# A recommendation tower on one core: the first unit selects from unsplit tables, and loads and layers change places

### Which function is being tuned?

```
e = stack([tbl_t[ids[:, t]] for t in range(26)], axis=1)         # 2048 x 26 x 128
sd = einsum('bfd,bd->bf', e, dense)                              # dense with each field
ss = einsum('bfd,bgd->bfg', e, e)                                # field with field
pairs = ss[:, iu, ju]                                            # 325 above the diagonal
h = concatenate([dense, sd, pairs, dense], axis=1)               # 2048 x 607
h = maximum(h @ W_top1 + b_top1, 0)                              # 512
h = maximum(h @ W_top2 + b_top2, 0)                              # 256
y = h @ W_top3                                                   # 2048 x 1
```

### What was edited?

In the first unit, only tables 1, 3, 5 and 7 (of the nine) are split before their selection; the other five are selected in one fp32 product from the table as it was loaded, and split afterwards, for the later units. All nine raw tables now have rooms of their own (three in `gram`, six in `eT`). The weights' loads and x of units 2 and 3 move from the start of the queue to behind the return of tile 0, and the sum w1d to step 3. Of the seven pieces of unit 6 that stood in the last slot of step 16, four now stand in slots 3 to 6 of step 15.

```diff
@@ -43,6 +43,11 @@
 LOTS = [list(range(n, min(n + 4, NG))) for n in range(0, NG, 4)]
 NL = len(LOTS)
 
+SPLIT_FIRST = [1, 3, 5, 7]
+SPLIT_ORDER = SPLIT_FIRST + [k for k in range(NS) if k not in SPLIT_FIRST]
 SLOTS = 8
 LOT_AT = {0: 0, 2: 1, 3: 2, 5: 3, 6: 4}
 PART = 4
@@ -83,8 +88,10 @@
     for _p, _at in enumerate([(3, 4), (3, 6), (4, 0), (4, 2), (4, 4), (4, 6), (5, 0)]):
         PIECE_AT.setdefault((2 * _u + _at[0], _at[1]), []).append((_u, _p))
 
-for _p in range(PIECES):
-    PIECE_AT.setdefault((TILES, SLOTS - 1), []).append((UNITS - 2, _p))
+for _p, _at in enumerate([(TILES - 1, 3), (TILES - 1, 4), (TILES - 1, 5), (TILES - 1, 6)] + [(TILES, SLOTS - 1)] * 3):
+    PIECE_AT.setdefault(_at, []).append((UNITS - 2, _p))
 
 def job_columns(job):
@@ -175,9 +182,10 @@
 
-        RAWS = 6
-        raws = [eT[:, 2:4, :, :, :].rearrange("p t q i f -> p (t q i f)")[:, k * CELLS * P:(k + 1) * CELLS * P]
-                for k in range(RAWS)]
+        rooms = [flat[:, k * CELLS * P:(k + 1) * CELLS * P] for flat, count in (
+                     (gram[:, :, :, :, :].rearrange("p b i g q -> p (b i g q)"), 3),
+                     (eT[:, 2:4, :, :, :].rearrange("p t q i f -> p (t q i f)"), 6)) for k in range(count)]
+        raws = [rooms[SPLIT_ORDER.index(k)] for k in range(NS)]
         w1x = h1T[:, :, :].rearrange("p c s -> p (c s)").rearrange("p (h n) -> p h n", h=2)
 
         turned = [pb(f"turned{i}", [P, 4, P]) for i in range(2)]
@@ -240,13 +248,9 @@
                   .then_inc(spread_in[i % IDS_RING], 16)
 
             def load_table(k):
-                if k >= RAWS:
-                    sp.wait_ge(table_hi_ready, k - RAWS + 1)
-                    sp.wait_ge(table_lo_ready, k - RAWS + 1)
-                raw = raws[k % RAWS]
                 flat = tables[SELECTED[k]].rearrange("(p c) d -> p (c d)", p=CP)
-                sp.dma_start(raw[0:112, :], flat[0:112, :]).then_inc(raw_in[k], 16)
-                sp.dma_start(raw[112:CP, :], flat[112:CP, :]).then_inc(raw_in[k], 16)
+                sp.dma_start(raws[k][0:112, :], flat[0:112, :]).then_inc(raw_in[k], 16)
+                sp.dma_start(raws[k][112:CP, :], flat[112:CP, :]).then_inc(raw_in[k], 16)
 
             def load_x(u):
                 if u >= X_RING:
@@ -276,33 +280,31 @@
                       .then_inc(pairs_in[T % 4], 16)
 
             sp.dma_start(ids[:, :, :], ids_cols).then_inc(ids_in, 16)
-            load_spread(0)
-            load_table(0)
-            load_spread(1)
-            load_table(1)
-            load_spread(2)
-            load_spread(3)
-            load_table(2)
+            for k in range(4):
+                load_spread(k)
+                load_table(k)
             load_x(0)
-            for k in range(3, NS):
+            load_table(4)
+            for k in range(5, NS):
+                load_spread(k - 1)
                 load_table(k)
-                load_spread(k + 1)
+            load_spread(NS - 1)
             load_x(1)
-            load_spread(NS + 1)
-            load_spread(NS + 2)
...
-            load_x(2)
-            load_x(3)
+            for k in range(3):
+                load_spread(NS + k)
+            def load_weights():
+                sp.dma_start(w1x[:, 0, :], W_top1[0:P, :]).then_inc(w_in, 16)
+                sp.dma_start(w1x[:, 1, :], W_top1[P + PAIRS:2 * P + PAIRS, :]).then_inc(w_in, 16)
+                sp.dma_start(w1p[0:PC, :, :], W_top1[P:P + PAIRS, :].rearrange("(c p) n -> p c n", p=PC))\
+                  .then_inc(w_in, 16)
...
 
             for s in range(1, TILES + 1):
                 if s % 2 == 1 and X_RING <= (s + 3) // 2 < UNITS:
@@ -318,6 +320,10 @@
                             load_spread(NS * (u + 1) + k)
                 store(s - 1)
                 bring_back(s - 1)
+                if s == 1:
+                    load_x(2)
+                    load_x(3)
+                    load_weights()
 
             sp.wait_ge(layer_out, PIECES * JOBS)
             sp.dma_start(out_v, y_all[:, :]).then_inc(out_done, 16)
@@ -366,9 +372,9 @@
                 made.then_inc(parts_made, 1)
 
             def lower_part(k):
-                dve.wait_ge(table_hi_ready, k + 1)
+                dve.wait_ge(table_hi_ready, SPLIT_ORDER.index(k) + 1)
                 nc.vector.tensor_tensor(table_lo[0:CP, k, :, :].rearrange("p c d -> p (c d)"),
-                                        raws[k % RAWS][0:CP, :],
+                                        raws[k][0:CP, :],
                                         table_hi[0:CP, k, :, :].rearrange("p c d -> p (c d)").bitcast(F32),
                                         ALU.subtract).then_inc(table_lo_ready, 1)
 
@@ -385,6 +391,9 @@
             def layer(job, p):
                 u, first, n = job_columns(job)
                 bank = layer_ps[(PIECES * job + p) % 2]
+                if job == 0 and p == 0:
+                    dve.wait_ge(w1d_ready, 1)
                 dve.wait_ge(layer_ready, PIECES * job + p + 1)
                 if p < L1:
                     nc.vector.tensor_scalar(h1T[:, p, first:first + n], bank[:, 0:n], b1[:, p:p + 1], 0.0,
@@ -397,16 +406,19 @@
                     nc.vector.tensor_copy(y_all[:, T:T + n // P], bank[:, 0:n // P]).then_inc(layer_out, 1)
 
             for k in range(NS):
+                make_part(0, 2 * k)
+                if k in SPLIT_FIRST:
+                    lower_part(k)
+                make_part(0, 2 * k + 1)
+            for n, k in enumerate(SPLIT_ORDER[len(SPLIT_FIRST):]):
                 lower_part(k)
-                make_part(0, 2 * k)
-                make_part(0, 2 * k + 1)
-            for h in range(PARTS_RING):
-                make_part(1, h)
-            dve.wait_ge(w_in, 16 * WEIGHTS)
-            nc.vector.tensor_tensor(w1d[:, :], w1x[:, 0, :], w1x[:, 1, :], ALU.add).then_inc(w1d_ready, 1)
-            dve.wait_ge(w1d_ready, 1)
+                if n < PARTS_RING:
+                    make_part(1, n)
 
             for s in range(1, TILES + 1):
+                if s == 3:
+                    dve.wait_ge(w_in, 16 * WEIGHTS)
+                    nc.vector.tensor_tensor(w1d[:, :], w1x[:, 0, :], w1x[:, 1, :], ALU.add).then_inc(w1d_ready, 1)
                 for m in range(SLOTS):
                     if m % 2 == 0 and copier(s - 1, m // 2) == 0:
                         copy_products(s - 1, m // 2)
@@ -427,7 +439,7 @@
         def _(act):
             def upper_part(k):
                 act.wait_ge(raw_in[k], 32)
-                nc.scalar.copy(table_hi[0:CP, k, :, :].rearrange("p c d -> p (c d)"), raws[k % RAWS][0:CP, :])\
+                nc.scalar.copy(table_hi[0:CP, k, :, :].rearrange("p c d -> p (c d)"), raws[k][0:CP, :])\
                   .then_inc(table_hi_ready, 1)
 
             def free(T):
@@ -449,6 +461,8 @@
                 i, t = NS * u + k, 2 * u % ET_RING
                 if k == 0:
                     free(2 * u + 1)
+                    if u == 1:
+                        act.wait_ge(table_lo_ready, NS)
                 act.wait_ge(parts_used, (CELLS // PART) * (i + 1))
                 nc.scalar.copy(eT[:, t:t + 2, :, :, FIRST_SELECTED + k].rearrange("p t q i -> p t i q"),
                                chosen_ps[i % 2][:, 0:UNIT].rearrange("p (t i q) -> p t i q", t=2, i=QUAD))\
@@ -465,7 +479,7 @@
             def copy_products(T, m):
                 at = T * BATCHES + m
                 if T == 0 and m == 0:
-                    act.wait_ge(table_lo_ready, NS)
+                    act.wait_ge(table_lo_ready, len(SPLIT_FIRST))
                 if m < 2 and T >= 2:
                     act.wait_ge(gram_stored[T % 2], stored(T - 2))
                 act.wait_ge(products_ready, at + 1)
@@ -474,11 +488,10 @@
                     product[m % 2][0:USED, 0:BATCH * PAIR * COLS].rearrange("p (k c) -> p k c", k=BATCH))\
                   .then_inc(products_out[1], 1)
 
-            upper_part(0)
-            upper_part(1)
+            upper_part(SPLIT_ORDER[0])
             for k in range(NS):
-                if k + 2 < NS:
-                    upper_part(k + 2)
+                if k + 1 < NS:
+                    upper_part(SPLIT_ORDER[k + 1])
                 copy_chosen(0, k)
                 if k in EARLY_LOTS:
                     copy_lot(0, EARLY_LOTS[k])
@@ -504,19 +517,26 @@
                 for q in cells:
                     k, c = divmod(q, CELLS)
                     i, at = NS * u + k, PARTS * u + q // PART
+                    whole = u == 0 and k not in SPLIT_FIRST
                     if c == 0:
-                        if u == 0:
-                            pe.wait_ge(table_hi_ready, k + 1)
-                            pe.wait_ge(table_lo_ready, k + 1)
+                        if whole:
+                            pe.wait_ge(raw_in[k], 32)
+                        elif u <= 1:
+                            pe.wait_ge(table_hi_ready, SPLIT_ORDER.index(k) + 1)
+                            pe.wait_ge(table_lo_ready, SPLIT_ORDER.index(k) + 1)
```

(21 more changed lines are left out.)

### Where does the old version spend its time?

One profiled execution on the slowest core, in us unless ns is written; L12 is line 12 of the kernel. 1 busy time (PEld: TensorE's weight loads), 2 busy tenths in 40 slices (PEclk: granted clock), 3 DMA queues, 4 the chain that ended last, 5 costly groups with the idle time before them and its releaser, 6 DMA issues.

```text
span 384.2 us, 9743 instructions
## 1 busy us (share of the span) xinstructions
PE 343.5 (89%) x3976; PEld 313.0 (81%) x3976; DVE 218.2 (57%) x656; ACT 153.2 (40%) x228; POOL 260.3 (68%) x279
## 2 busy tenths in 40 slices
PE   2776759979899999999999999998999999978986
PEld 1665659968799899988999889987998899967775
DVE  1989837663654755554762757563672766512232
ACT  2255325645244443445434544344343533442000
POOL 5777777777777777777777777777777777770000
PEclk9989989999999999999999999999999999998999
DMA  7999883554653455445843475446753484243300
GB/s 178 220 223 230 180 188 92 111 127 99 125 117 90 105 125 114 123 92 99 147 115 77 117 125 113 101 94 102 143 118 80 104 129 108 53 96 61 59 19 3
DMA packets 75922, 44.19 MB, mean 115 GB/s; under 512 B 53298, under 2 KB 69794, under 8 KB 75878
## 3 DMA queue, kind: packets, MB, share of 16 engines
q1 hardware_dynamic: 67174, 25.72, 35.5%
q0 software_dynamic: 8704, 17.84, 18.6%
HBM read 37.78 MB, written 5.76 MB: 113 GB/s over the span
## 4 chain that ended last, share of the span: by engine, by line
PE 57%; DMA 18%; SPq 9%; DVE 8%; issue 3%; POOL 2%; ACT 2%; POOLq 0%; DVEq 0%; ACTq 0%
PE chosen_ps L516 12%; PE chosen_ps L518 11%; PE product L546 10%; PE layer_ps L569 10%; DVE onehot L364 6%; DMA ids_spread<-in_ids_rows 6%; PE layer_ps L575 6%; PE turned L529 6%; DMA gram_dram<-gram 5%; PE layer_ps L563 3%; SPq L273 3%; DMA eT<-in_tbl 3%; DMA b<-in_b_top 3%; SPq L264 3%; POOL rows L343 2%
## 5 line engine op out<-in xcount | busy, mean ns | idle before, releaser
L343 POOL DMA_INDIRECT rows<-in_tbl,ids x272 | 259.6, 954 | 84.6 <-issue 75.9
L364 DVE TENSOR_SCALAR onehot<-ids_spread,row_of 128x256 fp32r<-128x256 int32 x576 | 180.1, 383 | 40.2 <-DMA ids_spread<-in_ids_rows 29.8
L516 PE MATMUL chosen_ps<-onehot,table_hi 125*128 125x256 f32 x576 | 157.3, 307 | 26.8 <-DVE onehot L364 26.8
L518 PE MATMUL chosen_ps<-onehot,table_lo 125*128 125x256 f32 x576 | 145.5, 286 | 0.0
L516 PEld LDWEIGHTS chosen_ps<-onehot,table_hi 125*128 125x128 f32 x576 | 112.6, 195 | 33.5 <-issue 16.1
L518 PEld LDWEIGHTS chosen_ps<-onehot,table_lo 125*128 125x128 f32 x576 | 112.3, 195 | 0.3
L472 ACT COPY gram<-product 118x416 f32<-118x416 f32 x58 | 53.4, 921 | 77.0 <-PE product L546 75.3
L443 ACT COPY eT<-turned 128x512 f32<-128x512 f32 (+1 forms) x80 | 52.4, 655 | 58.6 <-PE turned L529 57.2
L546 PE MATMUL product<-eT 128*54 128x52 f32 x2048 | 64.8, 217 | 2.8 <-ACT eT L461 1.3
L546 PEld LDWEIGHTS product<-eT 128*54 128x54 f32 x2048 | 57.0, 131 | 12.6 <-issue 3.9
L453 ACT COPY eT<-chosen_ps 128x256 f32<-128x256 f32 x72 | 46.1, 640 | 42.5 <-PE chosen_ps L518 42.4
(11 more groups left out here) (18 smaller groups left out, 46.2 us busy)
## 6 DMA issues: line engine op xcount, KB each, us to landing
ids_spread<-in_ids_rows SPq DMA_DIRECT2D x72, 128.0 KB
gram_dram<-gram SPq DMA_DIRECT2D x64, 87.8 KB
rows<-in_tbl,ids POOLq DMA_INDIRECT x272, 3.2
eT<-in_tbl SPq DMA_DIRECT2D x9, 448.0 KB
pairs<-gram_dram SPq DMA_DIRECT2D x32, 58.5 KB
xT<-in_xT SPq DMA_DIRECT2D x8, 128.0 KB, 4.5
pairs<-gram_dram SPq DMA_DIRECT2D x16, 45.5 KB
w1p<-in_W_top SPq DMA_DIRECT2D x1, 702.0 KB
```

The source lines that it names most:

```text
L343: nc.gpsimd.indirect_dma_start(out=rows[:, at % ROWS_RING, :], out_offset=None, in_=tables[GATHERED[j]], in_offset=bass.IndirectOffsetOnAx ...
L364: made = nc.vector.tensor_scalar(onehot[:, at % PARTS_RING, j, :], ids_spread[:, i % IDS_RING, :], row_of[:, c:c + 1], None, ALU.is_equal)
L516: nc.tensor.matmul(chosen_ps[i % 2][:, 0:UNIT], table_hi[0:CP, k, c, :], hot, start=(c == 0), stop=False)
L518: last = nc.tensor.matmul(chosen_ps[i % 2][:, 0:UNIT], table_lo[0:CP, k, c, :], hot, start=False, stop=(c == CELLS - 1))
```

### What were the times without the change?

| what | value |
|---|---|
| time, median of 3 runs | 385.44 us (385.03 to 386.43) |
| profiled execution: its time, its span | 386.02 us, 384.2 us |
| TensorE (PE) busy | 343.5 us, 89% |
| GpSimd (POOL) busy, gathers | 260.3 us, 68%; 272 issues |
| PE busy in 0 to 10, 10 to 20, 20 to 30 us | 1.97, 7.82, 7.74 us |
| PE busy in 30 to 40, 40 to 50, 50 to 60 us | 7.07, 7.47, 5.88 us |
| share of DMA in those six stretches | 0.77, 1.04, 1.05, 0.82, 0.97, 0.69 |
| PE busy in 85 to 330 us | 238.10 of 245 us |
| PE in the first unit and a half waited for one-hot columns | 19.1 us in 8 waits |
| VectorE waited for the weights' loads (before w1d) | 7.0 us, once |
| last gather issued; its rows transposed | 344.79 us; 348.80 us |

### What did the forecast say?

The prediction took the start as bound by transfers and VectorE's order of work, not by TensorE. It summed 385.4 + 3.5 (start) + 2.5 (end), less about 2 us swallowed in gather waits, to 389.5 us, range 381.5 to 395.

### Did it help?

Slower: a run takes 3.3% more time than it did.

The changed kernel takes 399.13 us (median of 4 runs, 395.6 to 400.38) against 385.94 us before: ratio 1.0332, 95% interval 1.0287 to 1.0377. It is slower by 3.3%, about 12.8 us, and lies above the predicted range. The direction was forecast, the size was not. Ratios and their intervals leave out executions more than 1.5% slower than the fastest of the same kernel, which the medians in us keep; such an execution was also the profiled one for the weights at the start, for all nine tables split, for the weights behind the spreads, and for copy before cast with the weights at the start.

A forecast was written before the change was run, and what follows sets the result against it.

The forecast's parts named there:

- The start: Up to the first store: VectorE's 7.0 us wait and five subtractions go, so that store comes 8 to 10 us earlier.
- The weights: Ahead of step 2's spreads: two x tiles and the weights add 12 to 13 us in the queue, so tile 2 stalls.
- the first term: At the start: the first store, at 65.27 us before, was to come 8 to 10 us earlier.
- Its picture of a queue: At step 2: spreads behind the x tiles and the weights' 14 us in the same queue come 12 to 13 us later.
- The end: Last tiles: the first moved piece waits some 5 us for tile 13's pairs; 2 to 3 us lost rather than 7 gained.
- the sum: Whole kernel: 385.4 + 3.5 + 2.5, less about 2 us of delay swallowed by gather waits, gives 389.5 us.
- both terms: At the end: 2 to 3 us lost by the moved pieces, and about 2 us of delay swallowed by gather waits.
- the other side: Whole kernel faster: early 8 us last, pairs return before the moved pieces, about 381.5 us; chance 0.24 faster by over 0.5%.

### Why was the prediction right in direction and wrong in size?

The kernel became slower by 12.8 us (ratio 1.0332) because the change made its start later where it was meant to be earlier, put 1.77 MB of weights and two x tiles into the stretch where tile 2's ids were awaited, and filled the room at the end, in which the kernel could have made delay good, with pieces that wait. In the two profiles, 13.8 us apart, 12.0 us are lost ahead of tile 14's first product, 11.7 of them by the end of tile 1's products, and 1.8 us behind it. So the main cause is the stall of tile 2: the spreads of its ids landed 9.3 us later behind the first store, VectorE and TensorE stood waiting for them, and there was no early start to set against it. Undone one at a time, each part is worth a large share of the loss: with the weights' loads back at the start the ratio was 1.0101 (8.9 us less than the changed kernel), with the pieces back in the last slot 1.0109 (8.6 us less), with copies ahead of casts on ScalarE 1.0184 (5.7 us less), with all nine tables split first 1.0109 (8.6 us less). These gains cannot be added: each is uncertain by 2 to 3 us against the same four executions of the changed kernel, and they overlap. With copies first and the weights at the start together the ratio was 1.0113, no better than with the weights at the start alone; with the pieces back as well it was 1.0047.

**The start: the step that failed.** The prediction said that the first store of products would come 8 to 10 us earlier, since VectorE's 7.0 us wait for the weights and five subtractions go, and that longer fp32 products fill idle time; so the kernel was to be only 3 to 4 us late behind tile 2. The store came 1.9 us later, at 67.21 us, and tile 1's last products 11.7 us. The 7 us wait did go. But the first product had become 6.6 us later, 52.3 against 45.7 us. ScalarE casts the next split table before it copies a finished selection out. With only every second table split first, that cast waits for a table three to five places further in the load order: selection 2 was copied at 32.03 us, behind a cast that waited until 31.08 us for table 7. TensorE stood still for 4.37 us meanwhile, and the fp32 selection that followed took 6.56 us at a granted clock of 0.56, nearly all at the lower level of 1.2 GHz, against 3.62 us for the same work at full clock (2.4 GHz). The prediction looked at what the change takes from VectorE and took ScalarE's order for unchanged, though the diff changes which tables it casts and when. The edit of that order alone brought the first product to 45.1 us and the first store to 60.0 us. That is no earlier than with the sum w1d moved alone in the kernel before (59.7 us), so selecting unsplit tables gained nothing there. Nor did the five subtractions leave the way to the first store: VectorE does them from 48.0 to 57.9 us, and a copy on ScalarE waits 3.08 us for the last. With all nine tables split first, and the loads as changed, the first store did come 8.2 us earlier than before the change, at 57.1 us. Four other kernels with the changed program up to this store issued it at 65.0 to 65.8 us, against 65.3 us before, so 1.9 us is the most that any of these profiles shows.

**The weights: right in kind, somewhat too dear.** The prediction said that two x tiles and the weights ahead of step 2's spreads cost 12 to 13 us, and that tile 2 stalls. From the first store's issue to the spreads' landing it was 12.9 us before (65.27 to 78.14) and 22.1 us after (67.21 to 89.35): 9.3 us more. VectorE waited 12.78 us there, where it was 3.58 us. With 1.9 us of late store and these 9.3 us the sum gives 11.2 us, and tile 1's last products were 11.7 us later. The prediction's net of 3 to 4 us failed through the first term, not through this one. Its picture of a queue was too simple, though. With the weights on a queue of their own, issued just ahead of the spreads, VectorE still waited 10.1 us, and the kernel took 395.2 us (4.2 us less than the changed kernel). With them just behind the spreads in the same queue, VectorE waited 11.35 us for the weights at w1d instead, and the ratio was 1.0223 (also 4.2 us less). It is their bytes in that stretch that cost, more than their place in line.

**The end: the wait was there, its price was mis-sized.** The prediction said that the first moved piece waits some 5 us for tile 13's pairs, ahead of products that do not need them, and that this loses 2 to 3 us; and that waits for gathered rows swallow 2 us of delay. The wait measured 4.62 us, and behind it the granted clock was 0.50 for 3.4 us, so the first piece took 2.88 us where the next took 1.46. From tile 14's first product to the end the kernel before took 46.2 us, the changed one 48.0 us, and the changed one with the pieces back in the last slot 42.5 us. So moving the pieces cost 5.5 us where the prediction had 2 to 3, and 3.7 us of delay were swallowed where it had 2: the two waits for rows (2.6 us) and most of the lower clock behind them were gone. Net, the end added 1.8 us against 0.5 in the sum; that these are so near is luck, as both terms were about half of what they measured. They are not independent either. On the kernel before, the move alone changed nothing measurable (386.6 us, ratio 1.0022, interval 0.9988 to 1.0056), since part of the wait falls where TensorE waited for rows anyway; in the changed kernel TensorE came 12 us late and waited for no rows. By time, taking the move back gained 8.6 us; the two profiles already differ by 2.5 us ahead of tile 14, where no edit differs, and what that is stays open. With the four pieces behind tile 14's products the kernel took 393.2 us, 5.6 us less than the changed kernel, but in its profile only 2.7 us of the gain lie in this stretch; what the place ahead of those products costs of its own is not settled.

**What the other side missed.** The prediction's strongest way to a faster kernel was an early start that lasts to the end, with 381.5 us. The runs speak against it: with only the sum w1d moved to step 3 in the kernel before, the first store came 5.6 us earlier and the time was 385.7 us (ratio 0.9989). GpSimd issues a gather every 1.25 us from 3.6 us on and ends at 344.8 us, and TensorE gave the early start back in 7.8 us of waits for rows instead of 2.6, of which 4.5 us came by 95 us already.

### What carries over to other kernels?

When a change alters which inputs an engine touches, follow every engine's program order through the new order of arrival: a copy that stands behind a cast waits for the cast's data, and the engine that needs the copy waits too. Loads taken off one wait must be put where their transfer has room, not only where the queue has a place. An early start is worth something only if no fixed-pace stream, here the gathers, sets the end; then room is to be looked for by moving work into the waits for that stream and keeping products out from behind them. Here that gave at most little: with the transposes one slot later, three pieces in the waits and w1d late, the kernel took 0.9959 of its time (0.992 to 0.9998), hardly told apart from w1d late alone (0.9989).

### What did the runs show of the hardware?

- A second issuing queue relieved the spreads little: issued 5.2 us earlier behind the first store (10.2 against 15.4 us), they let VectorE go on only 2.6 us earlier (19.5 against 22.2 us behind that store), while the weights moved beside them and the busy share of the transfer engines was 1.01.
- The same fp32 selection, 16 records, took 3.62 us at full granted clock, 5.20 us at a granted clock of 0.70 over its own stretch, and 6.56 us at 0.56, the last behind 4.37 us in which TensorE stood idle. A first one took 5.72 us from 7.17 us on, where the granted clock reads 1.00; what slowed it is not shown.
- A wait of TensorE near the end was followed by a stretch at the lower level of the clock in both kernels: 3.4 us at 0.50 behind 4.62 us of waiting in the changed kernel, and 3.4 us at 0.50 from 345.7 us in the one before, which began in a wait of 1.62 us. Such a wait cost more than its own length.
- A gather took 0.94 us and the gap behind it 0.30 us in the median of every profile. Longer ones were few: two of 1.8 us in the kernel before, at 8.7 and 21.0 us, where the start's loads kept the transfer engines at a share of 0.77 and 1.05; one of 1.97 us in the changed kernel at 56.8 us, where the share was 0.28; and single ones of 3.0 to 3.1 us in five of the fourteen profiles.
